# Moving guard loads to SyncE's queue and the weight quantisation to the start of cross-attention

### Which function is being tuned?

```python
x = _layernorm(x + _L0_attn_ref(x, ...))            # 16 query heads, 4 key/value heads, rotary, causal
x = _layernorm(x + _L0_xattn_ref(x, ctx_1024, ...)) # 16 heads, 77 keys, no mask
x = _layernorm(x + _L0_ffn_ref(x, w1, b1, w2, b2))  # D 256, H 1024

def _quant_per_tensor(x):
    scale = jnp.maximum(jnp.max(jnp.abs(x)), MIN_RANGE) / QP
    return (_ste_round(x / scale), scale)

def _qlinear(x2d, w, b):
    xq, sx = _quant_per_tensor(x2d)
    wq, sw = _quant_per_tensor(w)
    out = jnp.matmul(xq, wq.T) + b[None, :]
    return out * (sw * sx)
```

### Which lines change?

The guard loads of the cross steps are issued by SyncE instead of ScalarE, right behind the store of the step before. The loads of both feed-forward weights, their maxima, the all-reduce and the rounding move forward: the loads and the maxima to just ahead of the cross steps, the rest to iterations 0 to 2. The inversion of the last self-attention sums and the stores of the inverses also come ahead of the steps. Some loads around the last group (queries of halves 0 and 1, values and inverses of half 3) change order, `wo_g` is loaded later, and VectorE makes the third part of half 1's queries earlier.

```diff
@@ -932,7 +932,6 @@
             for x in over:
                 sp.sem_clear(x)
             sp.dma_start(wo_f[:, :, :], io["swo"].rearrange("(c p) n -> p c n", p=P)).then_inc(s["wo_f_in"], 16)
-            sp.dma_start(wo_g[:, :, :], io["xwo"].rearrange("(c p) n -> p c n", p=P)).then_inc(s["wo_g_in"], 16)
             sp.dma_start(wq, io["xwq"].rearrange("(c p) (m n) -> p c m n", p=P, m=KC)).then_inc(s["wq_in"], 16)
             for a in range(2):
                 sp.dma_start(scratch["xq_bias"].rearrange("(d a h) c -> a d (h c)", d=HD, a=2)[a],
@@ -983,38 +982,40 @@
                     for n in range(2, 6):
                         load_f_sums(n)
                 if after == 0:
-                    load_f_u(3)
                     store_parts(0)
-                    load_f_inv(3)
                     for a in range(2):
                         load_q(0, a)
+                    load_f_u(3)
+                    load_f_inv(3)
+                    store_parts(1)
+                    load_q(1, 0)
                 store_self(b, g, 1)
 
             run_groups(sp, group)
-            store_parts(1)
+            load_q(1, 1)
+            for side in range(2):
+                sp.wait_ge(self_stored[side], ALL_STORED)
+            for n in range(6, N):
+                load_f_sums(n)
             load_guard(0)
-            load_q(1, 0)
             load_guard(1)
-            load_q(1, 1)
+            sp.wait_ge(att.max_taken, NGRP * NF)
+            sp.dma_start(wo_g[:, :, :], io["xwo"].rearrange("(c p) n -> p c n", p=P)).then_inc(s["wo_g_in"], 16)
+            sp.wait_ge(self_pv, ALL_PV)
+            for k, name, chunks in ((0, "w1T", KC), (1, "w2T", HC)):
+                sp.dma_start(w[k].rearrange("p (c n) -> p c n", c=chunks),
+                             io[name].rearrange("(c p) n -> p c n", p=P)).then_inc(s[f"w_in{k}"], 16)
+            sp.wait_ge(s["recip_f"], 3)
+            for n in range(6, N):
+                store_f_inv(n)
 
             for i in range(N + 3):
                 for g in range(NG):
                     m = i * NG + g
                     if step(m - 1):
                         store_u(m - 1)
-                    if i == 0 and g == 0:
-                        for side in range(2):
-                            sp.wait_ge(self_stored[side], ALL_STORED)
-                        for n in range(6, N):
-                            load_f_sums(n)
-                    if i == 0 and g == 1:
-                        for k, name, chunks in ((0, "w1T", KC), (1, "w2T", HC)):
-                            sp.dma_start(w[k].rearrange("p (c n) -> p c n", c=chunks),
-                                         io[name].rearrange("(c p) n -> p c n", p=P)).then_inc(s[f"w_in{k}"], 16)
-                    if i == 1 and g == 0:
-                        sp.wait_ge(s["recip_f"], 3)
-                        for n in range(6, N):
-                            store_f_inv(n)
+                    if step(m + 2):
+                        load_guard(m + 2)
                     if g == 0:
                         if i >= 1 and half(i + 1):
                             load_q(i + 1, 1)
@@ -1286,12 +1287,6 @@
                 nc.scalar.activation(probs[0:CT, m % 2, 2 * x:2 * x + 2, :], st_ps[0:CT, :, :], ACT.Exp,
                                      scale=QK_SCALE).then_inc(s["exp_done"], 1)
 
-            def load_guard(m):
-                act.wait_ge(s["guard_done"], m + 1)
-                for k in range(2):
-                    nc.scalar.dma_start(q_aug[ROWS + k:ROWS + k + 1, m // NG % 2, m % NG].rearrange(
-                        "s h (c t) -> s (h c) t", t=P), guard[:, m % 2, k, :]).then_inc(guard_in[m % 2], 16)
-
             def take_u(m):
                 act.wait_ge(s["pv_done"], m + 1)
                 if m < 2:
@@ -1369,9 +1364,7 @@
                                 take_transposed_g(i - 3, x)
                         if g == 3 and x == 1 and half(i - 2):
                             normalise("g", i - 2)
-                    if step(m + 2):
-                        load_guard(m + 2)
-                    if i == 2 and g == 0:
+                    if i == 0 and g == 3:
                         act.wait_ge(s["w_inverted"], 1)
                         act.wait_ge(s["const_set"], 2)
                         for k in range(2):
@@ -1425,8 +1418,6 @@
                         invert_std("f", n)
                 if k == 20:
                     bias(0)
-                if k == 22:
-                    normalise_f(3)
 
             def group(b, g, after):
                 for u, (half, kb, q0, w, diag) in enumerate(units):
@@ -1449,11 +1440,12 @@
             run_groups(pool, group)
             invert_std("f", 2)
             bias(1)
+            normalise_f(3)
             for i in range(N + 3):
                 for g in range(NG):
                     if g == 0 and half(i + 2):
                         bias(i + 2)
-                    if g == 2 and i == 1:
+                    if g == 1 and i == 0:
                         pool.wait_ge(s["w_max"], 2)
                         pool.partition_all_reduce(w_over_all[:, :], w_largest[:, :], P, ROPMAX).then_inc(s["w_all_max"], 1)
                     if g == 1:
@@ -1558,19 +1550,22 @@
                     add_residual("f", n, a)
                 statistics("f", n)
             invert_self_sums(2, 6)
-            rest(0)
-            third_part(0)
-            rest(1)
+            for n in range(2):
+                rest(n)
+                third_part(n)
             for a in range(2):
                 add_residual("f", 2, a)
             statistics("f", 2)
             for m in range(3):
                 for c in range(CH):
                     maxima(m, c)
-                if m == 0:
-                    third_part(1)
                 if m >= 1:
                     split(m - 1)
+            invert_self_sums(6, N)
+            for k in range(2):
+                dve.wait_ge(s[f"w_in{k}"], 16)
+                nc.vector.tensor_reduce(w_largest[:, k:k + 1], w[k], AX_X, ALU.max,
+                                        apply_absolute_value=True).then_inc(s["w_max"], 1)
             for a in range(2):
                 add_residual("f", 3, a)
             for i in range(N + 3):
@@ -1601,19 +1596,13 @@
                                 add_residual("f", i + 4, x)
                             if x == 0 and half(i - 3):
                                 largest(i - 3)
-                    if i == 0 and g == 1:
-                        invert_self_sums(6, N)
-                    if i == 1 and g < 2:
-                        dve.wait_ge(s[f"w_in{g}"], 16)
-                        nc.vector.tensor_reduce(w_largest[:, g:g + 1], w[g], AX_X, ALU.max,
-                                                apply_absolute_value=True).then_inc(s["w_max"], 1)
-                    if i == 1 and g == 3:
+                    if i == 0 and g == 2:
                         dve.wait_ge(s["w_all_max"], 1)
                         scale_of(nc, w_over_all[:, :], weights["scale"][:, 0:2], s["w_scaled"])
                         dve.wait_ge(s["w_scaled"], 1)
                         nc.vector.reciprocal(w_inv[:, :], weights["scale"][:, 0:2]).then_inc(s["w_inverted"], 1)
-                    if i == 2 and g in (1, 3):
-                        k = g // 2
+                    if i in (1, 2) and g == 0:
+                        k = i - 1
                         dve.wait_ge(s["w_round"], k + 1)
                         nc.vector.tensor_scalar(weights["q"][:, k, :], w[k], MAGIC, None, ALU.subtract
                                                 ).then_inc(s["w_done"], 1)
```

### Where does the old version spend its time?

How to read it: one execution, slowest core, us unless ns; L and a number is a source line. 1 busy time by engine, 2 the same in 40 slices (tenths; PEclk the granted TensorE clock), 3 DMA queues, 4 the chain that set the end, 5 groups by cost and what they waited for, 6 DMA issues and landing times. The chain is left out here.

```text
span 978.1 us, 17879 instructions
## 1 busy us (share of the span) xinstructions
PE 831.2 (85%) x5356; PEld 359.7 (37%) x5356; DVE 718.0 (73%) x2004; ACT 600.9 (61%) x844; POOL 249.1 (25%) x285
## 2 busy tenths in 40 slices
PE   7968469999999998999999897788888878469585
PEld 4624013333333333333333343444554443232253
DVE  3869958888698887888988624575677445269897
ACT  2632337667666766667667576465767546359885
POOL 2000021122121221132221435121532111218076
PEclk9968559999899999999999999788899787669798
DMA  7665253222222112221112226877587673312022
GB/s 238 175 205 160 87 149 104 80 69 70 70 66 74 54 59 92 69 90 57 48 68 79 71 77 152 186 191 219 161 222 194 169 195 125 130 44 86 1 76 97
DMA packets 84040, 111.45 MB, mean 114 GB/s; under 512 B 26981, under 2 KB 57962, under 8 KB 80874
## 3 DMA queue, kind: packets, MB, share of 16 engines
q1 hardware_dynamic: 82026, 110.02, 38.1%
q10 hardware_dynamic: 1920, 0.25, 0.2%
HBM read 66.51 MB, written 42.94 MB: 112 GB/s over the span
## 5 line engine op out<-in xcount | busy, mean ns | idle before, releaser
L1233 ACT ACTIVATE tl_probs<-tl_scores_ps 128x1024 f32<-128x1024 f32 (+3 forms) x384 | 294.4, 813 | 163.0 <-PE tl_scores_ps L1054 162.2
L669 DVE CUSTOM_DVE_ANT_0 sa_unused<-sa_mx_ps,sa_mask 128x512 bf16<-128x512 f32 (+3 forms) x512 | 222.0, 486 | 36.9 <-PE sa_mx_ps L652 32.2
L652 PE MATMUL sa_mx_ps<-sa_k_aug,sa_q_aug 96*128 96x512 bf16 (+3 forms) x768 | 217.7, 345 | 22.0 <-DVE sa_part_max L669 11.7
L1054 PE MATMUL tl_scores_ps<-sa_q_aug,sa_k_aug 98*128 98x512 bf16 (+3 forms) x768 | 186.2, 333 | 22.4 <-DVE sa_guard L693 6.5
L673 DVE TENSOR_REDUCE sa_part_max<-sa_mx_ps 128x1 f32<-128x512 f32 x256 | 164.8, 682 | 27.7 <-PE sa_mx_ps L652 25.6
L1069 PE MATMUL tl_u_ps<-tl_probs,sa_v_aug 128*32 128x512 f32 (+3 forms) x1536 | 167.1, 508 | 1.7 <-POOL tl_probs L1438 1.6
L1438 POOL TENSOR_SCALAR_AFFINE_SELECT tl_probs<-tl_probs 128x512 f32<-128x512 f32 x128 | 81.4, 637 | 337.3 <-ACT tl_probs L1233 337.0
L652 PEld LDWEIGHTS sa_mx_ps<-sa_k_aug,sa_q_aug 96*128 96x128 bf16 x768 | 70.5, 99 | 177.0 <-DVE sa_part_max L669 104.6
L1054 PEld LDWEIGHTS tl_scores_ps<-sa_q_aug,sa_k_aug 98*128 98x128 bf16 x768 | 64.3, 99 | 97.3 <-ACT tl_probs L1233 37.6
L1286 ACT ACTIVATE tl_probs<-tl_scores_ps 77x1024 f32<-77x1024 f32 x64 | 65.1, 1017 | 52.9 <-PE tl_scores_ps L1132 47.9
L1500 DVE TENSOR_TENSOR residual<-sa_mx_ps,residual 128x512 f32<-128x512 f32 x32 | 22.1, 690 | 63.7 <-PE sa_mx_ps L1090 63.7
(11 more groups left out here) (153 smaller groups left out, 1085.7 us busy)
## 6 DMA issues: line engine op xcount, KB each, us to landing
u_self<-tl_u_sb SPq DMA_DIRECT2D x32, 256.0 KB, 2.8
u_cross<-tl_u_sb SPq DMA_DIRECT2D x32, 256.0 KB, 3.9
q_parts<-pj_parts SPq DMA_DIRECT2D x8, 768.0 KB, 3.7
sa_q_aug<-q_parts SPq DMA_DIRECT2D x16, 384.0 KB
xq_parts<-tl_parts SPq DMA_DIRECT2D x8, 768.0 KB, 6.4
sa_q_aug<-xq_parts SPq DMA_DIRECT2D x16, 384.0 KB, 5.7
pj_xT<-in_xT SPq DMA_DIRECT2D x8, 512.0 KB, 5.0
sa_q_aug<-q_parts SPq DMA_DIRECT2D x16, 256.0 KB
```

What stands on the lines that cost most here:

```text
L652: mm = pe.matmul(self.mx_ps[:, f % NMAX, at:at + w], self.q_aug[0:ROWS, g, h, c * P:(c + 1) * P], self.k_aug[0:ROWS, g, k0:k0 + w], start= ...
L669: last = nc.vector.tensor_tensor_reduce(self.unused[:, f % self.NMAX, at:at + w], scores_in, self.mask[:, TH - w:TH], 1.0, -3.0e38, ALU.ad ...
L1054: mm = pe.matmul(scores_ps[:, x, y, 0:w], k_self[0:ROWS + 2, g, kb * P:(kb + 1) * P], q_self[0:ROWS + 2, g, 2 * x + y, half * TH + q0:half ...
L1233: nc.scalar.activation(probs[:, u % NBUF, 2 * x:2 * x + 2, 0:w], scores_ps[:, x, :, 0:w], ACT.Exp, scale=QK_SCALE).then_inc(self_exp, 1)
```

### How fast was the old version?

| what | before |
|---|---|
| median of three runs | 980.05 us |
| the profiled execution, time | 980.1 us |
| its span | 978.1 us |
| granted TensorE clock, mean | 0.901 |
| PE busy | 831.2 us (85%) |
| DVE busy | 718.0 us (73%) |
| ACT busy | 600.9 us (61%) |
| POOL busy | 249.1 us (25%) |
| share of the 16 DMA engines taken by queue q1 | 38.1% |
| packets on q10 | 1,920 (0.25 MB) |

### What was expected?

TensorE was taken to set the pace, with gaps, at the handover and in the cross steps. Terms of -14, -6 and +14 us summed to -6 us, so 974 us, range 957 to 990 us.

### Faster or slower?

Change in run time: +1.4%.

| what | before | after |
|---|---|---|
| median of four runs | 979.45 us (977.85 to 980.1) | 993.26 us (991.8 to 995.18) |
| span of the profiled execution | 978.1 us | 993.1 us |
| granted TensorE clock, mean | 0.901 | 0.895 |
| PE / DVE / ACT / POOL busy | 831.2 / 718.0 / 600.9 / 249.1 us | 835.4 / 714.8 / 598.6 / 249.3 us |
| packets on q10 | 1,920 | none, the queue is gone |

The kernel is slower: the ratio is 1.0144, 95% interval 1.0113 to 1.0174, or 13.8 us. 974 us with a range of 957 to 990 us was forecast. Ratios leave out executions more than 1.5% above the fastest one of their kernel, medians do not.

What follows compares the result with a forecast made beforehand.

Steps and rivals of the forecast that it cites:

- guards and ScalarE's issue time: Handover and cross steps: guards issued earlier from SyncE and ScalarE's freed issue time, together about 14 us less.
- weight work out of iterations 1 and 2: Cross iterations 1 and 2: GpSimd's all-reduce (TensorE waits 3.48 us) and ScalarE's rounding go, about 6 us less.
- weight work at the handover: Handover: VectorE waits for both weight matrices, then two reductions and the all-reduce follow; 14 us of delay.
- the way to the other side: Cross steps start 25 us later behind query loads, guards keep half their waits: 988 us; slower given 0.32.
- The gains of 20 us: Cross steps: the forecast's two savings, 14 us from guards and ScalarE's issue time, 6 us from moved weight work.
- The rate taken for the weights: Handover: both weight matrices, 2 MB behind the query loads, take 7 us at the nearest stretch's 292 GB/s.
- Guards: five to six of seven waits gone: TensorE's guard waits, 17.2 us in 605 to 845 us: about 13 us go, some 3 us return in first iterations.
- ScalarE's issue time: 3 to 5 us: Cross steps: ScalarE no longer issues guards (1.15 us for one), worth 3 to 5 us over 32 steps.

### Why was the prediction wrong?

The forecast was 974 us, 5.5 us less than the kernel before (979.45), as the sum of -14 (guards and ScalarE's issue time), -6 (weight work out of iterations 1 and 2) and +14 (weight work at the handover). Measured were 993.26 us, 13.8 us more.

**The main cause** is the handover from self-attention to cross-attention. Counted in the traces from one and the same VectorE instruction, it now costs 22.7 us up to the second pair of scores of the first cross step, of which 15.1 us are left at the last scores. With the guard move alone, and the handover and the weight work left as they were, the ratio to the kernel before was 0.9964; with all of the change it was 1.0144, so what the change does to the handover and the weight work costs 1.8%. The cost has two parts that overlap.

- *SyncE's list holds what is ready.* The load of half 1's queries now stands ahead of the last self store, the first two guards, wo_g and the weights, and waits for the query parts to land: 12.0 us in one wait, where the kernel before had 1.8 us in two. The first guard was ready at 610.45 us and left at 624.34. `wo_g`, which TensorE's program wants ahead of the first cross step, left behind the first two guards and landed at 629.9, some 2 us after that guard: TensorE stood 8.91 us for the two. Together with 3.5 us by which its own work ahead of this wait came late, it started the cross steps 12.5 us later in relation to the work before them. With the order at the handover put back, the start was back within 0.7 us. With only the query loads moved behind the rest, 6.7 us of it came back; with only the self store moved ahead, 3.0 us. No run moved `wo_g` alone.
- *VectorE's list holds what is ready.* It takes the maxima of both weight matrices ahead of its residual add and the next row maxima, and TensorE needs that add for its next bank: it stood 7.49 us. When the start was early again it stood 12.85 us, of which some 5.0 us go with the inversion of the last sums, also moved ahead of that add, and the rest with the weights. With the weight work alone put back, the kernel took 987.85 us; with the order at the handover alone put back, 986.79 us. Each of the two parts by itself makes the traced end 10.7 to 10.8 us later, both 17.8.

Step by step:

- *The sum had one term of 14 us for the handover.* That step failed. VectorE's wait was seen and is about that size (15.4 us up to the second pair, when the early start is kept), though part of it was the sums' inversion, which the sum had at nothing; and the late start of 12.5 us was left out of the sum. It stood in the prediction only as the way to the other side, a start later by 25 us, for 988 us. That sentence named the mechanism (first guards behind both query loads, the last self store and the sums, weights behind those), not the load of `wo_g`. Its 25 us compare with 12.5 us at the first scores and 22.7 us at the second pair; its other half, guards that keep half of their waits, did not quite come (6.7 of 17.2 us stayed), and 993.26 us lie beyond its 988. It was given too little weight, though everything it needed was in the diff: a load with a wait, placed ahead of four other issues in one engine's list.
- *The gains of 20 us were sized too high as well.* The same two traces show 7.6 us: 3.5 us from the second pair of the first step to step 2, and 4.1 us from there to the last scores. Against the sum that is 12.4 us short, more than the 8.7 us by which the handover's 22.7 us exceed its 14 us. The next bullets take these terms one by one.
- *The rate taken for the weights, 292 GB/s or 7 us, was about right.* In the changed kernel they needed 8.6 us from the first issue to the second landing, at 280 GB/s. The 170 and 193 GB/s of the two windows of 10 us around them are low since SyncE had little out while it stood. What was missed is when they leave: at 627.51, behind everything else. One wait ahead of them was for the store of the query parts, which needed 12.5 us from issue to landing, where the kernel before had 3.7 us.
- *Guards: five to six of seven waits gone, about 13 us, 3 us given back.* The count was right: two waits stay, 6.7 of 17.2 us. The worth was not. With the guards alone moved, the ratio was 0.9964 (0.9925 to 1.0004), so 3.5 us less, at most 7.3 by the interval. The first iterations give back more than 3 us: the guard that had been late for step 6 is in time, and the next, issued behind the same iteration's large loads, makes step 7 wait 4.25 us; by step 8 that kernel was 3.0 us behind, after 3.9 us ahead at step 6. Steps 4 to 7 took 27.3 us before, 31.4 us with the guards alone moved, 31.3 us in the changed kernel, and 28.1 us in the changed kernel with the guards back on ScalarE. The Trainium skill, in "DMA: Bandwidth & Descriptors", section "Queues, rings and completion order", says that on each DMA engine the descriptors of one queue are consumed in ring order. The trace of the changed kernel agrees only in part: of the two DMAs of step 7's guard, behind values and inverses issued at 672.60 and 674.00, the second needed 9.2 us to land, so that the guard was used at 686.24 after 4.31 us of waiting, but the first, issued at 676.36, landed in 2.3 us; the median was 3.3 us.
- *Weight work out of iterations 1 and 2: 6 us.* About right. In the stretch where TensorE had waited for GpSimd, between the two pairs of scores of step 9, the time fell from 9.14 to 3.73 us, so 5.4 us; the 3.48 us wait went away.
- *ScalarE's issue time: 3 to 5 us.* Not seen as a gain of its own. From step 2's first to step 31's last scores the changed kernel needed 193.2 us, before 197.3: the 4.1 us hold all the later gains together, and no run parts them.

The rival theory, that the guards in the shared queue make the loss, is out for the kernel before, where with the guards alone moved it was not slower, and for the late handover, which was the same (42.78 and 55.04 us against 41.93 and 54.77) with the guards put back into the changed kernel. What the guard move gains or loses inside the changed kernel stays open: with the guards put back its four times were 981.49 to 997.28 us, and its one trace ended 7.3 us sooner. So do the 2.7 us more in the tail behind the last scores, which no run took apart.

### What carries over to other kernels?

When an issue is moved in an engine's program, look at what the engine waits for at the new place, and list what stands behind it: here a 12.0 us wait, and the loads and the second wait that followed it, sent a guard out 13.9 us after it was ready. Look also for waits that an engine takes early for data it needs late: TensorE stood for `wo_g` at 629.9 and used it at 703.27. Work taken out of a busy loop and put ahead of it is only free if the engines that meet it there have something else to do; two reductions of 2.29 us, which stood in line for their loads, were part of waits of TensorE of 7 to 13 us. And a wait that goes away in a pipelined loop is worth its length only if the next one does not take its place, so follow the steps behind it before adding up such waits.

### What was unexpected of the hardware?

- A queue of their own did not make the guards land sooner. On q10 (from ScalarE) the guards of the cross steps needed 1.6, 3.8 and 7.7 us (shortest, median, longest) from issue to landing; among the large transfers of q1, in the changed kernel, 1.7, 3.3 and 9.2 us. Only the longest got worse.
- The all-reduce over partitions is recorded with 0.38 us, but GpSimd's next instruction comes 7.36 us later, an idle time that is put down to issue. In the kernel before such idle time stood on both sides of it, 7.51 us ahead and 6.93 us behind. In the changed kernel GpSimd had waited 21.81 us for the maxima ahead of it, so what it costs there does not show. What GpSimd does in this time no trace says. The timeline of GpSimd in the kernel after:

```profile
638.59 0.38 POOL L1450 PARTITION_ALL_REDUCE tl_w_over_all<-tl_w_largest  x1 [21.81 <-DVE tl_w_largest L1567]
646.33 1.05 POOL L1399 TENSOR_TENSOR tl_ln_f<-tl_ln_f,tl_minus_half 128x4 f32<-128x4 f32 x1 [7.36 <-issue]
```

- TensorE's clock made the gap dearer. TensorE did nothing from 621.0 to 629.9 us; over 630 to 640 us it was granted half (0.50, so 1.2 of 2.4 GHz), and the query projection at 639.20 took 3.75 us for four matmuls, against 1.96 us in the kernel before.
